# The loads of x in the projection stage move from the ScalarE queue to the SyncE queue

## What was changed

The load of x for block (b+1, j) is no longer issued by ScalarE in `modulate`. SyncE issues it, ahead of the store of block (b, j), after the same semaphore `tr_done`. As SyncE issues in program order, the load comes after all stores of the blocks before. The last round of SyncE, which has no load, stands outside its loop; ScalarE's last round goes back into its loop.

```diff
-def staged(eng, *stages, peeled=0):
+def staged(eng, *stages):
...
-    with eng.Fori(1, B - peeled) as b:
-        for j in range(BPS):
-            turn(b, j)
-    for b in range(B - peeled, B):
+    with eng.Fori(1, B) as b:
         for j in range(BPS):
             turn(b, j)
...
+                def load(b, j):
+                    sp.dma_start(xin[:, j, :, :], x_v[bass.ds(b, 1), j].rearrange("o p j c -> (o p) j c")).then_inc(x_ld[j], 16)
+
                 def store(b, j):
                     par, tok = j % 2, j * BLK
                     sp.wait_ge(vcopy_done, BPS * b + j + 2)
...
+                def sequence(b, last):
+                    for j in range(BPS):
+                        if not last:
+                            sp.wait_ge(tr_done, BPS * b + j + 1)
+                            load(b + 1, j)
+                        store(b, j)
+
                 for j in range(BPS):
-                    sp.dma_start(xin[:, j, :, :], x_v[0, j]).then_inc(x_ld[j], 16)
+                    load(0, j)
...
-                with sp.Fori(0, B) as b:
-                    for j in range(BPS):
-                        store(b, j)
+                with sp.Fori(0, B - 1) as b:
+                    sequence(b, False)
+                sequence(B - 1, True)
...
                 def modulate(b, j):
                     t = BPS * b + j
                     act.wait_ge(tr_done, t + 1)
-                    if not isinstance(b, int) or b + 1 < B:
-                        nxt = x_v[bass.ds(b + 1, 1), j].rearrange("o p j c -> (o p) j c")
-                        act.dma_start(xin[:, j, :, :], nxt).then_inc(x_ld[j], 16)
                     act.wait_ge(v_done, t + 1)
...
-                staged(act, (0, norm), (1, modulate), (2, copies), (3, split), peeled=1)
+                staged(act, (0, norm), (1, modulate), (2, copies), (3, split))
```

## The program it belongs to

```python
mod = (_silu(L0_c) @ L0_wmod).reshape(B, 6, 1, -1)
sa, ca = mod[:, 0], mod[:, 1]
h = _layernorm(x, axis=-1) * (1 + ca) + sa
q_lat = (h @ Wq_down).reshape(b, t, H, L)          # k_lat, v_lat alike
q_c = jnp.einsum('bthl,ld->bhtd', q_lat, Wq_up_c)  # q_e, k_c, k_e, v alike
q = jnp.concatenate([q_c, _apply_rope(q_e, cos, sin)], axis=-1)
# then causal softmax(q k^T) v, Wc, a second layer norm, and the experts
```

## Baseline

| | |
|---|---|
| median of 3 | 3004.44 us |
| the profiled execution | 3011.46 us |
| its span | 3009.6 us |
| TensorE busy | 2603.8 us (87%) |
| VectorE / ScalarE / GpSimd busy | 1968.5 / 1481.5 / 771.4 us |
| `project` in the trace | about 61 to 309 us |
| 150 to 200 us: TensorE / VectorE / ScalarE / GpSimd busy | 44.60 / 45.07 / 32.65 / 25.10 us of 50 |
| 150 to 200 us: granted TensorE clock, DMA share | 1.00, 0.87 (246 GB/s) |

### Profiler output for the unedited kernel

One profiled execution on the slowest core, in us unless ns is written; L12 is line 12 of the kernel. 1 busy time (PEld: TensorE's weight loads), 2 busy tenths in 40 slices (PEclk: granted clock), 3 DMA queues, 4 the chain that ended last, 5 costly groups with the idle time before them and its releaser, 6 DMA issues. The chain is left out here.

```text
span 3009.6 us, 46513 instructions
## 1 busy us (share of the span) xinstructions
PE 2603.8 (87%) x16224; PEld 1333.4 (44%) x16225; DVE 1968.5 (65%) x2820; ACT 1481.5 (49%) x2726; POOL 771.4 (26%) x836
## 2 busy tenths in 40 slices
PE   6986389999999999989999999998665798898880
PEld 6553123333333333333333333331554677787770
DVE  4796398777867877777787778750564333565564
ACT  0565007777767777757777777777222211111110
POOL 0355210111111011111101101111357122573454
PEclk7998559999999999999999999999776899999995
DMA  3687950531551454154145314000864422453443
GB/s 109 176 246 211 140 103 11 117 87 39 120 118 45 81 118 90 36 117 100 53 94 118 43 34 72 13 13 18 238 184 140 145 87 89 135 162 114 127 128 120
DMA packets 210668, 315.39 MB, mean 105 GB/s; under 512 B 31312, under 2 KB 154336, under 8 KB 208192
## 3 DMA queue, kind: packets, MB, share of 16 engines
q1 hardware_dynamic: 157648, 200.26, 29.1%
q0 software_dynamic: 28944, 90.60, 10.1%
q10 hardware_dynamic: 23904, 22.29, 2.3%
HBM read 159.05 MB, written 153.22 MB: 104 GB/s over the span
## 5 line engine op out<-in xcount | busy, mean ns | idle before, releaser
L963 DVE TENSOR_REDUCE mxc<-ps 128x2 f32<-128x1024 f32 (+4 forms) x1168 | 1292.0, 1148 | 301.0 <-PE ps L855 150.3
L945 ACT ACTIVATE probs<-ps 128x512 f32<-128x512 f32 (+1 forms) x2240 | 1159.4, 590 | 403.6 <-PE ps L881 390.0
L855 PE MATMUL ps<-ks,qs 96*128 96x512 bf16 (+3 forms) x2560 | 701.8, 364 | 91.9 <-DMA vs<-v_ones 69.2
L881 PE MATMUL ps<-qs,ks 99*128 99x512 bf16 (+3 forms) x2560 | 687.5, 349 | 10.4 <-ACT probs L945 8.3
L895 PE MATMUL ps<-probs,vs 128*32 128x512 f32 (+3 forms) x5120 | 597.0, 543 | 14.1 <-POOL probs L818 14.1
L855 PEld LDWEIGHTS ps<-ks,qs 96*128 96x128 bf16 x2560 | 205.3, 99 | 557.1 <-issue 204.0
L818 POOL TENSOR_SCALAR_AFFINE_SELECT probs<-probs 128x512 f32<-128x512 f32 x256 | 162.2, 644 | 962.9 <-ACT probs L945 961.6
L881 PEld LDWEIGHTS ps<-qs,ks 99*128 99x128 bf16 x2560 | 221.3, 97 | 422.2 <-ACT probs L945 301.7
L1523 ACT ACTIVATE hid_t<-ps 128x512 f32<-128x512 f32 x125 | 74.6, 597 | 503.6 <-PE ps L1496 461.0
L1496 PE MATMUL ps<-x_t,w_at 128*128 128x128 f32 x2000 | 271.5, 293 | 48.6 <-DVE w_at L1544 42.7
L1496 PEld LDWEIGHTS ps<-x_t,w_at 128*128 128x128 f32 x2000 | 250.7, 204 | 90.9 <-issue 67.4
(11 more groups left out here) (171 smaller groups left out, 1910.1 us busy)
## 6 DMA issues: line engine op xcount, KB each, us to landing
ks<-k_parts SPq DMA_DIRECT2D x96, 256.0 KB, 15.2
qs<-q_parts SPq DMA_DIRECT2D x96, 256.0 KB, 16.4
v_ones<-vout SPq DMA_DIRECT2D x64, 256.0 KB, 3.0
vs<-v_ones SPq DMA_DIRECT2D x16, 1024.0 KB, 25.8
attn_t<-o_sb SPq DMA_DIRECT2D x64, 256.0 KB, 5.3
xs<-slot_x SPq DMA_DIRECT2D x128, 128.0 KB
slot_y<-ys ACTq DMA_DIRECT2D x122, 128.0 KB, 1.7
slot_x<-zero POOLq DMA_DIRECT2D x24, 640.0 KB, 6.1
```

The costliest lines, as they stand in the source:

```text
L855: ins = pe.matmul(o[:, h, :], qs[0:SROWS, r, h0 + h, i * P:(i + 1) * P], ks[0:SROWS, r, h0 + h, 512 * c:512 * c + w], start=first, stop=no ...
L881: ins = pe.matmul(o[:, h, :], ks[0:SROWS + MROWS, r, h0 + h, j * P:(j + 1) * P], qs[0:SROWS + MROWS, r, h0 + h, J * QJ + lo:(J + 1) * QJ], ...
L945: act.activation(probs[:, (NKT * r + m) % NPB, h0:h0 + nh, 0:QJ - lo], st_view(r, s), ACT.Exp, scale=DH ** -0.5).then_inc(exp_done, 1)
L963: dve.tensor_reduce(mxc[:, h0:h0 + nh, i, c], red_view(u, g0), AX_X, ALU.max).then_inc(red_done, 1)
```

## Expected

It took SyncE's order in the projection stage to decide, through a two-turn loop of late loads: 5 + 5 x 4.6 = 28 us on 3004.4, about 3032 us. It predicted 3031 us, range 3017 to 3043.

## Measured

Slower: a run takes 0.81% more time than it did.

The kernel after takes 3023.35 us (median of 6; 3021.91 to 3030.34) where the kernel before took 2999.68 us beside it (median of 6). The ratio is 1.0081, with a 95% interval of 1.0055 to 1.0106: slower by 23.7 us (16 to 32 us by the interval). The forecast was 3031 us, within 3017 to 3043.

The account below looks back on a forecast made before the run.

Parts of the forecast that it names:

- What ScalarE saves by issuing no loads (under half a us a turn) is worth little: Projection stage: ScalarE has room and waits 16.3 us for v stores, so saving under half a us a turn matters little.
- The load lands late, from block 5 on, by about 5 us each: Projection stage: SyncE's stores run far behind, so each norm from block 5 on finds its x about 5 us late.
- A loop over two turns of 30.7 us, less 0.5: Projection stage: late norm, split, 12 part stores and load take 30.7 us for two turns, now 25.6; 0.5 comes off.
- the shorter landing: Projection stage: the load, 5.0 us to land, lands a little sooner in a less crowded stage; no figure given.
- 0.5 us comes off for waits of ScalarE that vanish: Projection stage: vanishing ScalarE waits take 0.5 us off the two-turn loop, leaving some 4.6 us more for two turns.
- The first late norm costs 5 us: Projection stage: a cost of about 5 us for the first late norm, before five double turns of 4.6 us each.
- The other side: Projection stage: loads land in time, up to 16.3 us of v-store waits return, about 2993 us; no chance of its own.

## Review

### Why the prediction was right

**The main cause.** The kernel after is slower by 23.7 us because the load of x for block t+4 now stands in SyncE's order behind the twelve q and k part stores of block t-1, which wait for GpSimd's low parts (the last of the three bf16 parts that q and k are split into). It goes out about when VectorE's norm of that block wants it, so the norm waits, and a late norm makes the low parts of an earlier block late, and with them the load after next. With the same load on the same queue, but ahead of those twelve stores and their wait, the kernel took 2995.06 us, 0.9978 of before (0.9968 to 0.9988), and no norm after the first waited for x. So that order is what cost the time, not the queue on which the load is issued. A second run bears this out from the other side: with ScalarE issuing the load as before, but only at the end of its split of the block (the last of its work in a turn), the kernel took 3047.81 us (one execution).

**What ScalarE saves by issuing no loads (under half a us a turn) is worth little: small, but not nothing.** The prediction left it out of its sum. The ScalarE rows of the kernel before show a turn with a load and, at 224.35 us, one of the last turns, which have none left to issue:

```profile
198.83 0.30 ACT L514 ACTIVATE std<-mv,eps 128x4 f32<-128x4 f32 x1 [0.76 <-DVE mv L451]
198.96 0.38 ACTq L521 DMA_DIRECT2D xin<-in_L_attn_x  x1
199.46 1.45 ACT L525 ACTIVATE h_t<-ps,mod,ca 128x512 f32<-128x512 f32 x2 [0.33 <-issue]
...
224.35 0.30 ACT L514 ACTIVATE std<-mv,eps 128x4 f32<-128x4 f32 x1 [0.76 <-DVE mv L451]
224.55 1.43 ACT L525 ACTIVATE h_t<-ps,mod,ca 128x512 f32<-128x512 f32 x2
```

With the load, `h_t` starts 2.54 us behind the turn's norm (196.92 us), without it 2.12 us (222.43 us); behind `h_t` come the copies out of PSUM on which VectorE's rope waits. So a turn is shorter by about a third of a us. In the kernel after `h_t` starts 2.12 to 2.19 us behind the norm, and eleven turns without their waits for x take 12.50 us each, where they took 12.81. Two kernels whose loads land in time and stand elsewhere show the same: 12.47 us a turn with the loads on SyncE between the v stores and the part stores, 12.46 us with ScalarE issuing them at the start of its split. ScalarE being busy only 32.65 of 50 us said nothing of this: what counts is that the issue stood on the path of the turn.

The Trainium skill says of queues ("DMA: Bandwidth & Descriptors", section "Issuing engines are not separate DMA queues"): transfers of all issuing engines run on the same 16 DMA engines, and another issuer saves only sequencer time. The runs here agree: the load on SyncE well ahead of its use took 2995.06 and 3000.03 us by its place, on ScalarE at the start of split 2999.91 us, against 3002.6 us for the kernel before beside them; what the issuer saved is the 0.42 us above.

**The load lands late, from block 5 on, by about 5 us each: right in kind.** This was read from the order alone: the v stores at 197.00 us were those of block 7, and the norm of block 11 stood at 196.92 us. In the trace after, the norm of block 5 is the first to wait (5.22 us), and nine of the ten blocks behind it wait too; that of block 6 comes 3.6 us later than before (136.14 for 132.58 us) without a wait of its own. But only every second block waits 3.2 to 5.2 us; those between wait at most 1.3 us. All ten waits are 28.5 us; less what the turns themselves got shorter (0.7 us up to block 4, 3.4 us behind it), that is the 24.4 us by which block 15 is late.

**A loop over two turns of 30.7 us, less 0.5: right in kind, some 0.8 us too long.** The measured loop between blocks 11 and 13 is 29.4 us: 16.8 us from the norm to the part stores, 8.5 us for those, 4.1 us from the load to the norm. The forecast had 17.3 us for the first term, norm to part stores (196.92 to 214.18 us), before its 0.5 us was taken off, and 5.0 us of landing; for the shorter landing it named "a little" and took off nothing (30.7 - 0.5 - 25.6 = 4.6). Landing was the term that was mis-sized: 5.0 us was the median in the kernel before, where the loads went out behind v stores (5.3 us with the loads on SyncE right behind the v stores). In the kernel after they go out ahead of them, and it is 4.1 to 4.6 us from load to norm, 4.4 on average. Over blocks 5 to 15 two turns take 29.6 us, 4.07 us more than before, and not the 4.6 us of the sum.

**0.5 us comes off for waits of ScalarE that vanish: the right size from the wrong source, which was luck.** The waits for v stores did vanish, but they were not on the loop. ScalarE's copy of v at 204.50 us waits 1.78 us in the kernel before and not at all in the same turn after, and from the start of rope to GpSimd's low part it is 6.9 us in both (202.86 to 209.80 and 218.19 to 225.12 us). What got shorter is norm to rope, 5.51 us for 5.94, and that is the load that ScalarE no longer issues.

**The first late norm costs 5 us: 4.1 us measured.** It does wait 5.22 us for its x, but VectorE was ready for it 1.15 us earlier than in the kernel before (118.42 for 119.57 us). So the sum is 4.1 + 5 x 4.07 = 24.4 us at the norm of block 15, where 28 us was said. About 1 us of it comes back behind that norm, as attention's first load is 23.3 us later.

**3031 us was 7.7 us too high, and more than half of that is the start.** 4.8 us is the kernel before itself: the forecast added to 3004.4 us, the median of three executions, and the six have 2999.68. The other 2.9 us is the rise.

**The other side, in which the loads land in time and up to the 16.3 us of waits for v stores come back: it didn't come, and its mechanism is not the one that saves time.** When the load lands in time and stands behind the v stores, the stage is shorter than before (attention's first load at 305.09 us for 311.25 us) and the whole kernel 6.6 us faster by the ratio, 0.9978. But the waits for v stores there are still 12.0 us, and with ScalarE issuing at the start of its split they are 6.8 us, for turns of the same length (12.47 and 12.46 us). So waits of that size cost the turn nothing. They do once they grow: with the load just ahead of the v stores, and one block earlier than in the kernel after, they are 29.4 us, the longest 3.8 us, and the kernel took 3000.03 us. Why 2995.06 and 2999.91 us differ by 4.9 us, where attention's first load differs by 1.8 us, stays open.

### What to carry to other kernels

Before a prefetch is moved to another engine's queue, find its instruction's neighbours there: the load goes out when the queue's program order reaches it, not when its own semaphore is ready (here at 237.96 us, right behind the part stores, for a room that was free at 189.01 us). Number the blocks on the rows (which block is stored now, which is normalised now) and compare the new issue time plus landing with the time of first use. If the load is late and the stores ahead of it depend, through some engines, on the consumer of an earlier load, a loop closes: its cost is the length of the loop, less what the same turns take now, and not the landing alone. A few instructions forward in the same queue can be the whole difference. And look where the issue stands in the engine that gives it up: 0.4 us ahead of work that the turn waits for cost a third of a us a turn here, and nothing at the start of split, however much room the engine had.

### What the runs showed of the hardware

A row that I took over from before turned out not to be a fixed cost. VectorE's four scalings of x (the tensor_scalar of the norm) take 2.98 us together in a turn of the kernel before, and 1.38 us in the turns of the kernel after in which GpSimd's low part has ended before the scalings start. The first of the four is the long one, and it ends with GpSimd's instruction. From the timeline of before, where GpSimd's two low parts ran until 188.47 us:

```profile
184.25 4.22 POOL L504 TENSOR_TENSOR parts<-raw,parts 128x1024 bf16<-128x1024 f32 x2 [4.72 <-ACT parts L549]
```

```profile
186.60 2.01 DVE L460 TENSOR_SCALAR xin<-xin,mv,rstd 128x256 f32<-128x256 f32 x1
```

The start of the same turn in the kernel after, where the low parts of the block (208.91 to 213.12 us) were over when it began:

```profile
215.14 1.38 DVE L467 TENSOR_SCALAR xin<-xin,mv,rstd 128x256 f32<-128x256 f32 x4
```

One takes 0.40 us by the median, and that one 2.01 us, until 188.61 us, just behind the end of GpSimd's. The Trainium skill has this in "SBUF — State Buffer", section "Who interferes with whom": VectorE in a two-port mode and GpSimd share a pair of ports as an exclusive lock, and the second to come blocks fully. The trace agrees in that the whole delay sits in one instruction that ends with the other engine's; no run here took GpSimd's work away to show it, but with ScalarE issuing the load at the end of its split GpSimd's low part is over before the scalings start in each turn from block 4 to block 14, and all eleven take 1.38 or 1.39 us. In the loop it gave next to nothing back: the 1.60 us that VectorE saved there turned into a longer wait for ScalarE's copy out of PSUM, which comes next (1.66 us, where the turn at 196.92 us of before has 0.50 us). From norm to rope it is 5.51 us, and 5.56 us in the kernel with the load between the v stores and the part stores, where the scalings still take 2.98 us.

```profile
218.19 0.01 DVE L479 LOAD_MASK_SELECT rot<-raw  x1 [1.66 <-ACT raw L538]
```

The granted TensorE clock was 1.00 from 100 to 250 us before. In the kernel after it is 0.90 from 150 to 250 us, with idle stretches ahead of the transposes such as the 4.09 us before 216.58 us; the sixteen matmuls that took 7.03 us took 9.16 us in that turn. Full clock is 2.4 GHz, and 1.2 GHz is the other level. It does not seem to have set the time: ScalarE's copies of the products start 3.45 to 3.53 us behind the norm in the turns of the kernel after and in the last turns of the kernel before alike, the loop runs through VectorE, ScalarE, GpSimd and SyncE, its parts sum to the 29.4 us without TensorE, and ScalarE's waits for the products of q and k are 5.9 us in the whole stage, where they were 5.6 us.
